# Sixteen of 32 gate and value blocks per half computed by seven block products instead of eight

### What does this kernel compute?

```python
xn = _layernorm(x, axis=-1)
x = x + attn(xn, Wq, Wk, Wv, Wa, ba, Wo, gamma, beta) + ffn(xn, ...)   # attn: gated linear attention, 8 heads of 64
...
def _L0_ffn_ref(x, ...):                       # D_IN 1024, D_HID 4096
    h = silu(tlin(x, w1_w, w1_s)) * tlin(x, w2_w, w2_s)      # called U here: gate (w1) and value (w2)
    h = gelu(tlin(h, h1_w, h1_s))
    h = gelu(tlin(h, h2_w, h2_s))
    return tlin(h, w3_w, w3_s)                 # tlin(x, w, s) = x @ w.T * s; weights are -1, 0 or 1
```

### Which lines change?

Blocks 4 to 19 of the 32 in each half are no longer computed as two units of gate and value. The weights of gate and value are taken as two rows, the two halves of the 1024 input features as two columns, and the two tiles of 512 tokens as the two columns of the result: a product of 2 by 2 blocks, done by seven products (P1 to P7) of four matmuls each. Four sums of weights per block and four sums of activations per half go to VectorE, three copies per block from PSUM go to ScalarE. The silus of a block's two tiles stand one behind the other. The weights of v lie in the upper half of region 3 now and those of wo in region 9; both are loaded at other points. U borrows five ring slots instead of three.

```diff
+W_FIRST, W_END = 4, 20
+W_ORDER = [(i - (name == "P4"), name) for i in range(W_FIRST, W_END + 1)
+           for name in ("P1", "P5", "P4", "P6", "P3", "P2", "P7")]
...
+            def block_product(h, i, name):
+                X, Y, Z = w_banks(i)          # pu[2 * (i % 2)], pu[3], pu[1]
...
+                if name == "P1":
+                    pe.wait_ge(ve_u, N_U * h + (2 * i - 1 if i == W_FIRST else 2 * i - 2))
+                    pe.wait_ge(u1_ld[i % 3], u_loads(h, i))
+                    bank, w, x = X, a11, x_block(0, 0)
+                elif name == "P5":
+                    if i > W_FIRST:
+                        pe.wait_ge(ve_c12, n)
+                    pe.wait_ge(ve_us, 4 * n + 1)
...
+                elif name == "P4":
+                    pe.wait_ge(ve_c22, n + 1)
...
+                elif name == "P6":
+                    pe.wait_ge(ac_cy, n + 1)
+                    pe.wait_ge(ve_us, 4 * n + 2)
...
+                elif name == "P3":
+                    pe.wait_ge(ac_p5, n + 1)
+                    pe.wait_ge(ve_us, 4 * n + 4)
+                    bank, w, x = Z, s4, x_block(1, 1)
+                elif name == "P2":
+                    bank, w, x = Y, a12, x_block(1, 0)
+                else:
+                    pe.wait_ge(ac_cu, n + 1)
+                    pe.wait_ge(ve_us, 4 * n + 3)
...
+                for ic in range(4):
+                    op = pe.matmul(bank, w[:, ic * 128:(ic + 1) * 128], x[:, ic, :],
+                                   start=(ic == 0 and name in ("P1", "P5")), stop=True,
+                                   skip_group_check=True)
+                op.then_inc(pe_wu, 1)
...
+            def u_first(h, k):            # ahead of the attention's work of slot k
...
+                elif k % 2 == 0:
+                    block_product(h, i, "P1")
+                    block_product(h, i, "P5")
+                else:
+                    block_product(h, i, "P3")
+                    block_product(h, i, "P2")
...
+            def u_second(h, k):           # behind it
...
+                    if i > W_FIRST:
+                        block_product(h, i - 1, "P4")
+                    block_product(h, i, "P6")
+                elif by_blocks(k):
+                    block_product(h, i, "P7")
...
# VectorE
+            def block_sums_ahead(h, i):   # end of the odd slot before block i
+                ve.wait_ge(u2_ld[i % 3], u_loads(h, i))
+                ve.tensor_tensor(s1, a21, a22, ALU.add).then_inc(ve_us, 1)
+                ve.tensor_tensor(s2, s1, a11, ALU.subtract).then_inc(ve_us, 1)
+            def block_sums(h, i):         # even slot, behind the attention's work
+                ve.tensor_tensor(a21, a11, a21, ALU.subtract).then_inc(ve_us, 1)
+                ve.tensor_tensor(s4, a12, s2, ALU.subtract).then_inc(ve_us, 1)
+            def block_c12(h, i):          # odd slot, first: waits for P3
+                ve.scalar_tensor_tensor(save[1][:, :], Z, 0.0, save[1][:, :], ALU.bypass, ALU.add)
+            def block_out1(h, i):         # next even slot, first: waits for P7, then for the second silu
+                ve.scalar_tensor_tensor(save[0][:, :], X, 0.0, save[0][:, :], ALU.bypass, ALU.add)
+                ve.scalar_tensor_tensor(u_out(oc, 1), save[0][:, :], s2c[:, oc:oc + 1], save[1][:, :], ...)
+            def block_out0(h, i):         # next even slot, last: waits for P4
+                ve.scalar_tensor_tensor(u_out(oc, 0), X, s2c[:, oc:oc + 1], w_sil[h][:, :], ...)
...
# ScalarE
+                    if by_blocks(k) and k % 2:
+                        block_copy_u2(h, k // 2)      # odd slot, first: save[1] <- X, waits for P6
...                                                    # the attention's work of slot k
+                    if by_blocks(k) and k % 2 == 0:
+                        block_copies(h, k // 2)       # even slot: Y <- X after P1, save[0] <- Z after P5
...
+                    elif k % 2:
+                        block_silus(h, k // 2)        # odd slot, last: w_sil <- silu(Y), save[1] <- silu(save[1])
```

More of the change, by code:

```diff
@@ L60, in ring_index @@
 def ring_index(g, j):
-    return 5 * g + 3 * (g // N_P + 1) + j
+    return 5 * (g + g // N_P + 1) + j
 def slot(g, j):
@@ L68, in u_slot @@
 def u_slot(h, j):
-    return ((5 * N_P + 3) * h + j) % NSLOT
+    return ((5 * N_P + 5) * h + j) % NSLOT
 SLOT_LOADS = {}
@@ L96, with by_blocks, plain @@
 U_UNIT += [(i, ti) for i in range(3, NHC) for ti in range(NTT)]
-U_DONE = [max(k for k, u in enumerate(U_UNIT) if u[0] == i) + 1 for i in range(NHC)]
+W_FIRST, W_END = 4, 20
+N_WB = W_END - W_FIRST
+N_S = N_U - 2 * N_WB
+W_ORDER = [(i - (name == "P4"), name) for i in range(W_FIRST, W_END + 1)
+           for name in ("P1", "P5", "P4", "P6", "P3", "P2", "P7")]
+W_ORDER = [(i, name) for i, name in W_ORDER if W_FIRST <= i < W_END]
+W_INDEX = {step: n + 1 for n, step in enumerate(W_ORDER)}
+N_WP = len(W_ORDER)
+def by_blocks(k):
+    return 2 * W_FIRST <= k < 2 * W_END
+def plain(k):
+    return k if k < 2 * W_FIRST else k - 2 * N_WB
+U_DONE = {i: plain(max(k for k, u in enumerate(U_UNIT) if u[0] == i)) + 1
+          for i in range(NHC) if not W_FIRST <= i < W_END}
+TX_AT = (4, 5, 6, 7)
 EARLY = 3
@@ L201, in build_program @@
         ve_u = sem("ve_u")
+        pe_wu = sem("pe_wu")
+        ac_cy = sem("ac_cy")
+        ac_p5 = sem("ac_p5")
+        ac_cu = sem("ac_cu")
+        ac_si = sem("ac_si")
+        ve_us = sem("ve_us")
+        ve_tx = sem("ve_tx")
+        ve_c12 = sem("ve_c12")
+        ve_c22 = sem("ve_c22")
         wp_ld = sems("wp_ld", 2)
@@ L283, in build_program @@
             for j in range(3):
-                top = ring_at[u_slot(h, j)]
+                top = ring_at[u_slot(h, 2 + j)]
                 w1b[3 * h + j] = sb(f"w1b{h}_{j}", [128, NDC * 128], BF16)
                 w2b[3 * h + j] = sb(f"w2b{h}_{j}", [128, NDC * 128], BF16)
+        w_sum, w_sil = [], []
+        for h in range(2):
+            top = ring_at[u_slot(h, 0)]
+            w_sum += [sb(f"w_sum{h}_{j}", [128, 3 * 512], BF16) for j in range(2)]
+            w_sil.append(sb(f"w_sil{h}", [128, 512], F32))
         top = region_at[8]
@@ L317, in build_program @@
         o_sb = sb("o_sb", [128, NIC * TH], BF16)
-        wv_at = top
+        wo = sb("wo", [128, NIC * D], BF16)
+        top = region_at[9]
+        tx = [sb(f"tx{i}", [128, 4 * 512], BF16) for i in range(4)]
+        top = region_at[3] + NKC * 512
         wv = sb("wv", [128, NIC * NDC * 128], BF16)
-        top = wv_at
-        wo = sb("wo", [128, NIC * D], BF16)
         top = region_at[10]
@@ L373, in operand, with w_banks, w_blocks, x_block @@
             return region[LAYER_IN[st][name]][:, c0 * 512:c1 * 512]
+        def w_banks(i):
+            return pu[2 * (i % 2)][:, :], pu[3][:, :], pu[1][:, :]
+        def w_blocks(h, i):
+            w1, w2, s = w1b[3 * h + i % 3], w2b[3 * h + i % 3], w_sum[2 * h + i % 2]
+            return (w1[:, 0:512], w1[:, 512:1024], w2[:, 0:512], w2[:, 512:1024],
+                    s[:, 0:512], s[:, 512:1024], s[:, 1024:1536])
+        def x_block(c, ti):
+            return xn[:, :].rearrange("q (c t) -> q c t", t=TH)[:, 4 * c:4 * c + 4, ti * 512:(ti + 1) * 512]
         def u_out(oc, ti):
@@ L494, in load_u @@
             def load_u(h, i):
-                if i >= 3:
-                    gp.wait_ge(pe_u, N_U * h + U_DONE[i - 3])
+                if i - 3 in U_DONE:
+                    gp.wait_ge(pe_u, N_S * h + U_DONE[i - 3])
+                elif i >= 3:
+                    gp.wait_ge(pe_wu, N_WP * h + W_INDEX[i - 3, "P4"])
                 gp.dma_start(out=w1b[3 * h + i % 3][:, :], in_=w1_d[U_ORDER[i]].rearrange("p c o -> p (c o)")
@@ L516, in load_weights @@
                         gp.wait_ge(ve_s4, pg + 1)
+                elif before >= 0 and before - (5 * N_P + 5) * h < 2:
+                    gp.wait_ge(pe_wu, N_WP * (h + 1))
+                    gp.wait_ge(ve_u, N_U * h + 2 * W_END)
                 elif before >= 0:
-                    gp.wait_ge(pe_u, N_U * (h + 1))
+                    gp.wait_ge(pe_u, N_S * (h + 1))
                 oc = c + (LAYER_PAIRS[st] if j in (RA21, RA22) else 0)
@@ L550, in gpsimd_program @@
                     load_u(h, 0)
+                    gp.wait_ge(pe_w, N_STEP * (N_P * h - 1) + AFTER_P6)
+                    gp.wait_ge(ve_s4, N_P * h)
                     load_u(h, 1)
                     load_u(h, 2)
-                    gp.wait_ge(pe_w, N_STEP * (N_P * h - 1) + AFTER_P6)
                 load_proj(h, 0)
                 load_proj(h, 1)
+                if h:
+                    gp.wait_ge(pe_w, N_STEP * (N_P * h - 1) + AFTER_P2)
                 gp.dma_start(out=wv[:, :], in_=wv_d.rearrange("q c o -> q (c o)")).then_inc(wv_ld, 16)
@@ L563, in gpsimd_program @@
                             load_proj(h, j)
-                    if 2 * i - 4 <= V_AT[-1] + 1 < 2 * i - 2:
-                        gp.wait_ge(pe_pj, N_G * h + G_INDEX["v", NT128 - 1] + 1)
```

(150 more changed lines are left out.)

### Where does the old version spend its time?

The page is one execution under the profiler, slowest core; times in us unless marked ns, Lnnn a source line. Parts: engine busy times, 40 slices in busy tenths (PEclk is TensorE's granted clock), DMA queues, the critical chain, the costliest instruction groups (busy, mean ns, idle before and its releaser), DMA issues.

```text
span 2411.8 us, 30730 instructions; the slowest of 8 cores (2405.6 to 2411.8 us)
## 1 busy us (share of the span) xinstructions
PE 2361.0 (98%) x11248; PEld 1087.4 (45%) x11472; DVE 872.1 (36%) x1145; ACT 652.8 (27%) x1038; POOL 238.4 (10%) x462
## 2 busy tenths in 40 slices
PE   6999999999999999999899999999999999999998
PEld 3444444444444444444444444444444444444443
DVE  4234752222243222227532447422222522222253
ACT  4776211111111111112326751111111111111110
POOL 1111100000000000000011111000000000000000
PEclk9999999999999999999999999999999999999999
DMA  7354765555555555557974649655555555555576
GB/s 146 61 84 83 132 144 87 87 88 86 88 86 90 85 89 85 89 86 148 175 121 62 91 76 152 127 88 86 89 87 88 87 88 86 89 86 89 86 135 131
DMA packets 84961, 239.08 MB, mean 99 GB/s; under 512 B 9424, under 2 KB 9552, under 8 KB 84304
## 3 DMA queue, kind: packets, MB, share of 16 engines
q0 software_dynamic: 63936, 195.06, 50.2%
q1 hardware_dynamic: 20880, 42.03, 7.5%
HBM read 415.32 MB, written 16.78 MB: 179 GB/s over the span
## 4 chain that ended last, share of the span: by engine, by line
PE 95%; DMA 2%; DVE 1%; issue 1%; ACT 0%; SPq 0%; DVEq 0%; ACTq 0%
PE pX L756 40%; PE pZ L756 20%; PE pu L631 18%; PE pY L756 10%; PE pG L660 3%; DMA xin<-x 1%; PE pG L669 1%; DMA out<-res_t 1%; PE pH L749 1%; PE pG L749 1%; PE pT_x L598 0%; PE pH L724 0%; PE pH L733 0%; DVE xn_tile L850 0%; DVE stats L839 0%
## 5 line engine op out<-in xcount | busy, mean ns | idle before, releaser
L756 PE MATMUL pX<-region,ring 128*128 128x512 bf16 x4516 | 1023.4, 379 | 4.8
L756 PEld LDWEIGHTS pX<-region,ring 128*128 128x128 bf16 x4608 | 450.0, 98 | 543.2
L756 PE MATMUL pZ<-region,ring 128*128 128x512 bf16 x2259 | 518.9, 380 | 2.5 <-issue 0.2
L756 PEld LDWEIGHTS pZ<-region,ring 128*128 128x128 bf16 x2304 | 225.5, 98 | 273.0 <-issue 2.2
L1068 DVE TENSOR_TENSOR ring<-ring,ring 128x2048 bf16<-128x2048 bf16 x72 | 88.2, 1225 | 588.1 <-PE pY L756 588.1
L756 PE MATMUL pY<-region,ring 128*128 128x512 bf16 x1128 | 258.3, 379 | 1.3
L631 PE MATMUL pu<-xn,w1b 128*128 128x512 bf16 x990 | 241.1, 383 | 4.7 <-DVE xn L865 2.2
L631 PE MATMUL pu<-xn,w2b 128*128 128x512 bf16 x1009 | 241.0, 381 | 0.8
L1053 DVE TENSOR_TENSOR ring<-ring,ring 128x2048 bf16<-128x2048 bf16 x72 | 88.2, 1225 | 385.6 <-PE pX L756 385.6
L875 DVE SCALAR_TENSOR_TENSOR region<-pu,cv,save 128x512 bf16<-128x512 f32 x128 | 96.0, 750 | 294.5 <-ACT save L1154 195.5
L756 PEld LDWEIGHTS pY<-region,ring 128*128 128x128 bf16 x1152 | 112.5, 98 | 135.9
(11 more groups left out here) (110 smaller groups left out, 1378.0 us busy)
## 6 DMA issues: line engine op xcount, KB each, us to landing
ring<-h1t POOLq DMA_DIRECT2D x128, 512.0 KB, 6.1
ring<-h2t POOLq DMA_DIRECT2D x128, 512.0 KB, 6.1
w1b<-w1t POOLq DMA_DIRECT2D x64, 256.0 KB, 4.9
w2b<-w2t POOLq DMA_DIRECT2D x64, 256.0 KB, 5.7
ring<-w3t POOLq DMA_DIRECT2D x32, 512.0 KB, 11.0
xin<-x SPq DMA_DIRECT2D x16, 512.0 KB, 9.9
xf_t<-xf SPq DMA_DIRECT2D x32, 256.0 KB, 9.4
res<-xf_t SPq DMA_DIRECT2D x32, 256.0 KB, 10.0
```

The costliest lines, as they stand in the source:

```text
L756: op = pe.matmul(bank[:, :], w[:, kc * 128:(kc + 1) * 128], region[b][:, kc * 512:(kc + 1) * 512], start=(start and kc == 0), stop=True, s ...
```

### How fast was the old version?

| what | before |
|---|---|
| time, median of 3 (lowest to highest) | 2410.12 us (2410.1 to 2411.24) |
| profiled execution: its time, its span on the slowest core | 2413.34 us, 2411.8 us |
| TensorE busy / granted clock of that core | 2361.0 us (98%) / 0.997 |
| VectorE / ScalarE busy | 872.1 us (36%) / 652.8 us (27%) |
| ScalarE busy from 60 to 220 us, four stretches of 40 us | 31.55 + 27.14 + 31.13 + 31.60 = 121.4 us |
| TensorE's waits from 20 to 330 us, all together | 4.4 + 2.2 + 0.5 + 0.2 = 7.3 us |
| weights of U, issue to landing (w1, w2; 256 KB each) | 4.9 us, 5.7 us |
| chain that ended last, share of TensorE | 95% |

### Did it help?

Slower: a run takes 0.79% more time than it did.

| what | after |
|---|---|
| time, median; before in the same comparison | 2430.59 us; 2411.0 us |
| ratio to before, 95% interval | 1.0079 (1.0067 to 1.0091) |
| profiled execution: its time, its span on the slowest core | 2428.23 us, 2426.7 us |
| granted clock of that core | 0.995 |

The kernel is 19.6 us slower. The medians are over all runs; in some runs the cores of one die had a lower clock and took longer, and ratios and intervals, here and in the experiments, use the other runs alone.

What follows compares the result with a forecast made beforehand. TensorE was taken to bound the kernel, busy 2361 of 2411.8 us. Fewer matmuls gave 2410.1 - 27.5 = 2382.6 us; 10 us of waits made it about 2392 us, between 2384 and 2407.

Steps and rivals of the forecast that it cites:

- The gain: On TensorE, each block takes 28 matmuls for 32, 6.02 us for 6.88 us; 27.5 us saved in all.
- The term of waits: In attention slots, copies behind ScalarE's logarithm and exponential come late: some four places per half at 1.2 us, 10 us in all.
- ScalarE's load in the attention's slots: ScalarE runs in order there and was busy 121 of 160 us before the change.
- the cover of two products: Each copy or sum between products has 1.72 us of cover, enough for one operation of 0.6 to 0.7 us.
- The table loads: On ScalarE, paired silus share a 1.28 us load; 18 loads stood before 28 silus; loads saved about pay for copies.
- The empty slots: Slots without attention work: no stall expected, as two products cover each copy or sum on a free engine.
- its own rival: In each of 24 attention blocks, products wait for a whole 1.28 us table load: 31 us, ending at 2413 us; slower 0.11.

### Why was the prediction wrong?

The forecast was 2392 us: 27.5 us off for 128 matmuls fewer, 10 us back for late copies. The kernel took 2430.59 us, 19.6 us more than before.

**The gain was right.** A product of four matmuls took 0.87 us, and 128 weight loads fewer were run; at 0.215 us each, the fewer matmuls are worth 27.5 us.

**The term of waits failed, by almost a factor of five.** The forecast set it to 10 us, for some eight copies of ScalarE that come 1.2 us late; waits and what follows from them cost 27.5 + 19.6 = 47 us. The main cause, as far as the runs show it: in the slots that also carry the attention, TensorE waits for results of VectorE and ScalarE that come late. Each block gives VectorE six operations and ScalarE three more there, where both already work for the attention, in order. With these nine cut to one column the kernel took 2411.06 us, 1.4 us more than before, where the whole change cost 19.6 us: the nine are worth 18.2 of the 47 us. VectorE's six alone gave 11.2 us, ScalarE's three 7.4 us. Of the other 29 us, moving the attention's matmuls of queries and keys one slot later gave 5.7 us (2407.22 us), and cutting the silus besides 7.5 us (2399.68 us); some 16 us stay open.

**VectorE's load was not summed.** The forecast added up ScalarE's load in the attention's slots (121 of 160 us) and not VectorE's. A block of two slots costs VectorE 4 weight sums of 0.42 us, 2 sums from PSUM of 0.69 us and 2 products of 0.75 us, 4.6 us, where two products of 0.75 us, 1.5 us, stood before. In the two slots around 226 us there is no attention projection to give TensorE other work, and VectorE also has two pairs of masks (1.28 us a pair) and four multiplications for keys and queries of 0.68 to 1.21 us: it ran through almost without rest while TensorE stood still for 3.83 us. ScalarE, which was summed, was late as well.

**The wrong instruction was watched.** The forecast counted the cover of two products, 1.72 us, for the products' own copies and sums. These wait little: 5.0 us in the first half and 1.7 us in the second. It is the attention's matmuls that wait, 13.8 and 13.7 us: the change put two products ahead of them where sixteen matmuls, 3.45 us, stood, and the rest of the slot's products behind. That order alone, put into the kernel before with none of the new work, cost 9.5 us (2419.52 us). Moving the matmuls of queries and keys one slot later in the changed kernel gave 9.8 us (2419.74 us). Placing all products ahead of the attention instead lost another 5.5 us (2434.72 us): then a product waits for the copy that stands behind ScalarE's logarithm.

**The table loads paid for part of the copies, not all.** The forecast let the table loads that the paired silus save about pay for the copies. From 60 to 220 us the loads fell from 36 to 23 (23.1 + 10.3 + 10.3 + 2.6 us to 14.1 + 7.7 + 5.1 + 2.6 us, 16.8 us less), against 24.6 us of copies. And the silus, now two in a row, let later copies wait: with them cut as well, after work and order, the time fell by 7.5 us more.

**The empty slots were not all empty.** The forecast expected no stall in slots without the attention. In the first half the first blocks waited 2.5 us for a copy that stood behind ScalarE's last tiles of the layer norm.

**The clock was left out.** Behind the 3.83 us wait TensorE ran at 1.2 GHz, the lower of its two levels: four matmuls took 1.68 us, so about 0.42 us each for 0.22 us. The granted clock of those 7 us was 0.58, which makes some 2.9 us lost there (an estimate, 0.42 of 7 us). The Trainium skill (TensorE: Matmul & The Clock Gate, section "Wait — 56ns, not 53.3ns?") gives 215.7 ns from start to start for a matmul of 512 columns at 2.4 GHz and 426.7 ns at 1.2 GHz; the trace agrees with both.

**What is open.** The shares overlap: the later queries gave 9.8 us alone, but only 5.7 us with the nine operations cut. With work, order and silus all changed, the kernel still took 2399.68 us, 11.8 us less than before and not 27.5 us less. Of what is left, most is waits of the attention's matmuls for masks and for the exponential of the keys, 9.4 us on one core; no run split these, and what causes them stays open.

The forecast gave slower a chance of 0.11; its own rival (a table load per attention block, 2413 us) had the direction, but neither the engines nor the size.

### What carries over to other kernels?

Fewer matmuls at the price of small sums and copies cost more than they saved here, where the queues of the other engines already carry a second piece of work in order. In such a place, sum the load of every engine slot by slot, not only that of the busiest. And when a block of matmuls is cut in two around other work, count the cover that this other work loses: its waits are the ones that grow. A quick test of both is to cut the added operations to one column, and to put the new order into the old kernel.

### What did the runs show of the hardware?

Idle time of TensorE was paid more than once. After waits of 3.83 and 3.88 us in the changed kernel, and of 2.88 us with sums and copies cut, the next matmuls ran at the 1.2 GHz level before the clock rose again; here is that stretch in the kernel with both cut, around its 2.88 us wait:

```profile
216.00:224.00 8.00, 4.96 (x35) 2.28 (x33) 6.83 (x15) 4.11 (x7) 0.38 (x1) 1.00 0.54 66
224.00:228.00 4.00, 3.71 (x17) 1.45 (x18) 0.82 (x3) 0.00 (x0) 0.85 (x2) 0.57 0.00 0
```

It does not follow every such wait. Over the eight cores and both halves, the clock fell at all 16 waits of 3.8 to 4.1 us in the changed kernel, at 13 of 16 waits of 2.9 to 3.1 us with sums and copies cut, and at 9 of 16 waits of 2.4 us in the kernel before with gate and value split around the attention. With the queries and keys later, where the longest wait of this stretch was 1.75 us, it fell in one case of 16 (granted clock 0.57 from 1413 to 1417 us on one core).

The other thing not expected: an operation of VectorE on 128x512 bf16 takes 0.42 us and one on 128x2048 takes 1.22 us, so four small sums cost 1.7 us where one large costs 1.2 us.
